# Feed forward that normalises the rows it gathers, and a shorter choice of experts

**Profiler page.** The page is one execution under the profiler, slowest core; times in us unless marked ns, Lnnn a source line. Parts: engine busy times, 40 slices in busy tenths (PEclk is TensorE's granted clock), DMA queues, the critical chain, the costliest instruction groups (busy, mean ns, idle before and its releaser), DMA issues. The chain is left out here.

```text
span 1926.8 us, 43575 instructions
## 1 busy us (share of the span) xinstructions
PE 1441.7 (75%) x11515; PEld 1131.4 (59%) x11515; DVE 1321.4 (69%) x4196; ACT 974.4 (51%) x2663; POOL 923.8 (48%) x992
## 2 busy tenths in 40 slices
PE   5635777767667677667676767785936999999997
PEld 4524666656566666556565656642934667666665
DVE  6545787878778888788878888769872455445445
ACT  4654666666666666667666667613651211221121
POOL 0275766666666676666666666033002432232211
PEclk9866888888888888888888888887557999999999
DMA  6353433333333343333333334051486632233300
GB/s 210 112 144 85 111 101 97 100 96 96 97 92 97 92 104 91 89 99 97 97 92 97 100 88 102 2 185 34 110 149 210 185 88 56 95 98 83 103 6 7
DMA packets 136386, 192.53 MB, mean 100 GB/s; under 512 B 53461, under 2 KB 103488, under 8 KB 136124
## 3 DMA queue, kind: packets, MB, share of 16 engines
q0 software_dynamic: 46400, 128.83, 25.0%
q1 hardware_dynamic: 89276, 62.03, 12.0%
q10 hardware_dynamic: 576, 0.39, 0.1%
HBM read 164.75 MB, written 35.61 MB: 104 GB/s over the span
## 5 line engine op out<-in xcount | busy, mean ns | idle before, releaser
L663 POOL DMA_INDIRECT G<-table,srcs x784 | 748.0, 954 | 371.5 <-issue 218.7
L809 PE MATMUL bank<-x_sb,oh 128*128 128x264 f32 x1968 | 528.1, 426 | 5.9 <-DVE acc L1048 3.8
L809 PEld LDWEIGHTS bank<-x_sb,oh 128*128 128x128 f32 x1968 | 410.7, 217 | 83.9 <-issue 6.5
L1025 DVE TENSOR_TENSOR x_sb<-G,bank 128x1024 f32<-128x1024 f32 x246 | 292.3, 1216 | 72.2 <-issue 67.4
L767 PE MATMUL bank<-ident,scm 128*96 128x128 f32 x82 | 24.5, 299 | 372.3 <-ACT scm L682 372.3
L1628 ACT ACTIVATE G<-bank,b1s 128x465 f32<-128x465 f32 (+1 forms) x128 | 85.7, 669 | 384.2 <-PE bank L1601 384.2
L720 ACT ACTIVATE dist<-iota_n,drel 128x128 bf16<-128x128 f32 x820 | 248.6, 396 | 0.0
L767 PEld LDWEIGHTS bank<-ident,scm 128*96 128x96 f32 x82 | 10.4, 127 | 378.2 <-issue 378.2
L1569 POOL DMA_INDIRECT out<-ohT,tabs x64 | 67.8, 1059 | 282.5 <-DVE ohT L1681 270.0
L704 ACT COPY ohT<-bank 128x768 bf16<-128x768 bf16 x164 | 123.1, 802 | 116.1 <-PE bank L778 116.1
L1048 DVE TENSOR_TENSOR acc<-acc,bank 128x264 f32 x246 | 105.0, 427 | 88.4 <-PE bank L809 80.1
(11 more groups left out here) (263 smaller groups left out, 2535.0 us busy)
## 6 DMA issues: line engine op xcount, KB each, us to landing
G<-table,srcs POOLq DMA_INDIRECT x784
acc<-in_L_ffn_w SPq DMA_DIRECT2D x8, 1024.0 KB, 7.6
table<-hrow SPq DMA_DIRECT2D x49, 132.0 KB, 1.7
rows_d<-G SPq DMA_DIRECT2D x7, 899.5 KB, 13.0
out<-rows_d SPq DMA_DIRECT2D x1, 6250.0 KB
rows_d<-acc SPq DMA_DIRECT2D x6, 1024.0 KB, 8.4
G<-in_x SPq DMA_DIRECT2D x3, 1664.0 KB, 17.0
w1f<-in_L_ffn_w SPq DMA_DIRECT2D x4, 1024.0 KB, 5.3
```

The source lines that it names most:

```text
L663: pool.indirect_dma_start(Gf2[:, o:o + ROW], None, table, bass.IndirectOffsetOnAxis(srcs[:, w * SUB + j:w * SUB + j + 1], 0)).then_inc(s_g ...
L809: mm = pe.matmul(bAG[(r + u) % 2][:, 0:ROW], oh[:, r % 2, j, :], W[:, j * ROW:(j + 1) * ROW], start=(s == 0), stop=(s == SUB - 1))
L1025: dve.tensor_tensor(W4[:, u * SUB:(u + 1) * SUB].rearrange("p s h g -> p (s h) g")[:, :, 0:HC], g, e.unsqueeze(2).to_broadcast([P, SUB * H ...
```

**Old kernel.**

| | us |
|---|---|
| time, median of 3 (lowest to highest) | 1932.93 (1927.35 to 1935.43) |
| profiled execution: its own time, its span | 1928.53, 1926.8 |
| busy TensorE, VectorE, ScalarE, GpSimd | 1441.7 (75%), 1321.4 (69%), 974.4 (51%), 923.8 (48%) |

**Task.**

```python
x = x + _L0_gnn_ref(_layernorm(x), edge_index, ...)      # graph attention, 100000 edges
x = x + _L0_ffn_ref(_layernorm(x)[None], ...)[0]

def _L0_ffn_ref(h, gate_w, gate_b, w1, b1, w2, b2):       # D 256, E 8, w1 256x1024, w2 1024x256
    C = max(1, math.ceil(1.25 * T / E))
    x = h.reshape(T, D)
    probs = softmax(x @ gate_w + gate_b)
    idx = argmax(probs); prb = probs[idx]
    pos = (cumsum(one_hot, axis=0) * one_hot).sum(-1) - 1
    kept = pos < C
    buf = zeros((E, C, D)).at[idx, where(kept, pos, C)].set(x, mode='drop')
    hmid = relu(einsum('ecd,edf->ecf', buf, w1) + b1)
    ybuf = einsum('ecf,efd->ecd', hmid, w2) + b2
    y_tok = ybuf[idx, minimum(pos, C - 1)] * (prb * kept)[:, None]
    return nan_to_num(y_tok, posinf=1e4, neginf=-1e4)
```

**Patch.**

`rows_d` keeps 260 values a row: the sum, the scale `rs`, the shift `nmr`, the probability and a zero. The normalised rows are neither computed nor stored in the second stage; one store of 16 bytes a row takes the four small values. In the third stage ScalarE normalises each gathered tile into `xnb`, with scale and shift read from the gathered row. GpSimd issues the first two gathers at the end of the second stage. In the choice, part of the logits' correction is done ahead, the counting matmuls read bf16, the slot is found with fewer operations, and the product by `pcol` is ScalarE's.

```diff
-    XR = 2 * D + 1
+    XR = D + 4
...
+            extra = Gf[:, 0:NB * 4].rearrange("p (t c) -> p t c", c=4)
...
 sp  (second stage)
-                sp.wait_ge(v_prb, 1)
-                for t0 in range(0, NB, GT):
...
-                    sp.wait_ge(w_n, t1)
-                    sp.dma_start(rows_d[t0 * P:t1 * P, D:XR]..., xn1[:, t0:t1, :]).then_inc(s_xst, 16)
+                sp.wait_ge(v_prb, 4)
+                sp.dma_start(rows_d[:, D:XR].rearrange("(t p) c -> p t c", p=P), extra[:, :, :]).then_inc(s_xst, 16)
+                sp.wait_ge(s_xst, 16 * NSTORE)
 pool
-                pool.iota(e8[:, :], [[1, NX]], base=0, channel_multiplier=0,
+                pool.iota(e8[:, :], [[SL, NX]], base=-FAR, channel_multiplier=0,
...
+                pool.wait_ge(v_ti, 1)
+                pool.wait_ge(s_xst, 16 * NSTORE)
+                for m in range(EARLY):
+                    pool.indirect_dma_start(xe[0][:, m, :], None, rows_d, bass.IndirectOffsetOnAxis(ti[:, m:m + 1], 0),
+                                            bounds_check=NB * P - 1, oob_is_err=False).then_inc(s_xe00, 16)
 act
-                for t in range(NORM_FIRST):
-                    norm_x1(t)
                 act.wait_ge(v_dl, 1)
                 act.activation(pe_, dl, ACT.Exp).then_inc(a_p, 1)
-                for t in range(NORM_FIRST, NB):
-                    norm_x1(t)
+                for h in range(2):
+                    t0, t1 = h * MH, min(NB, (h + 1) * MH)
+                    act.wait_ge(v_hi, 2 * h + 1)
+                    act.activation(mvt[:, t0:t1, 1, :], oh_hi[:, t0:t1, :], ACT.Copy, scale=pcol[:, 0:1]).then_inc(a_mv, 1)
 pe
-                pe.matmul(bank[4][:, 0:NE], tri[:, :], first..., start=True, stop=True)
-                pe.matmul(bank[5][:, 0:NE], ones[:, :], first..., start=True,
+                pe.matmul(bank[4][:, 0:NE], tri_b, first_b..., start=True, stop=True)
+                pe.matmul(bank[5][:, 0:NE], ones_b, first_b..., start=True,
 dve
+                dve.wait_ge(s_par, 32)
                 chained(dve.tensor_tensor(tot, over_e(nmr), over_t(cs), ALU.mult))
+                chained(dve.tensor_tensor(tot, tot, over_t(gb), ALU.add))
+                dve.wait_ge(w_l, NG)
+                chained(dve.tensor_tensor(L, bank[4]..., over_e(rs), ALU.mult))
                 chained(dve.tensor_tensor(L, L, tot, ALU.add))
-                chained(dve.tensor_tensor(L, L, over_t(gb), ALU.add))
...
+                dve.tensor_copy(extra[:, :, 0], rs[:, :]).then_inc(v_prb, 1)
+                dve.tensor_copy(extra[:, :, 1], nmr[:, :]).then_inc(v_prb, 1)
+                dve.memset(extra[:, :, 3], 0.0).then_inc(v_prb, 1)
...
-                chained(dve.tensor_tensor(fp, pos, first, ALU.mult), False)
-                chained(dve.tensor_tensor(fe, first, e8..., ALU.mult))
-                chained(dve.tensor_reduce(posf[:, :], fp, AX_X, ALU.add), False)
-                chained(dve.tensor_reduce(ef[:, :], fe, AX_X, ALU.add), False)
-                chained(dve.tensor_reduce(fsum[:, :], first, AX_X, ALU.add))
...
+                chained(dve.scalar_tensor_tensor(kept, pos, float(CAP), first_b, ALU.is_lt, ALU.mult), False)
+                chained(dve.tensor_tensor(spot, pos, e8..., ALU.add))
+                chained(dve.tensor_tensor(spot, spot, kept, ALU.mult))
+                chained(dve.tensor_reduce(sfar[:, :], spot, AX_X, ALU.add))
...
-                    chained(dve.tensor_scalar(mvt[:, t0:t1, 1, :], oh_hi[:, t0:t1, :], pcol[:, 0:1], None, ALU.mult))
 sp  (third stage)
-                sp.wait_ge(s_xe[0], 16 * MT)
+                sp.wait_ge(s_xe[0], 16 * (MT - EARLY))
                 sp.dma_start(out, rows_d[0:N, 0:D]).then_inc(s_oc, 16)
 pe
-                    pe.wait_ge(s_xe[r], 16 * MT * (n + 1))
                     for half in range(2):
+                        pe.wait_ge(k_x, 2 * t + half + 1)
...
-                                                  xe[r][:, c, D + k * P:D + (k + 1) * P], ident[:, :])
+                                                  xnb[r % 2][:, c, k * P:(k + 1) * P], ident[:, :])
 act
                 act.wait_ge(s_b, 32)
...
+                def norm(t, r, n):
+                    wait_for(act, m_t, t - 1)
+                    for m in range(MT):
+                        if m % (MT // 2) == 0:
+                            arrived(act, t, r, n, m)
+                            own(act, gate_act)
+                        o = act.activation(xnb[r % 2][:, m, :], xe[r][:, m, 0:D], ACT.Identity, scale=xe[r][:, m, D:D + 1],
+                                           bias=xe[r][:, m, D + 1:D + 2])
+                        if m % (MT // 2) == MT // 2 - 1:
+                            o.then_inc(k_x, 1)
...
-                slots(act, NI, 4, [(0, relu)])
+                RF = FC // 2 + 1
+                slots(act, NI, 4, [(1, relu(range(RF))), (0, norm), (1, relu(range(RF, FC)))])
```

More of the change, by code:

```diff
@@ L1064, in build @@
         ti = tabs[:, 0:NT]
+        CH = SL // 2
+        MT = CH // P
+        FETCH = 3
+        EARLY = MT // 2
+        oe = KD * F + FC * D
+        xe = [acc[:, oe + i * MT * XR:oe + (i + 1) * MT * XR].rearrange("p (m d) -> p m d", m=MT) for i in range(4)]
+        oe += 4 * MT * XR
+        xnb = [acc[:, oe + i * MT * D:oe + (i + 1) * MT * D].rearrange("p (m d) -> p m d", m=MT) for i in range(2)]
+        assert oe + 2 * MT * D <= NB * ROW
+        s_xe = [sem(f"s_xe{i}") for i in range(4)]
+        s_xe00 = sem("s_xe00")
         w1f = sb("w1f", [P, KD, F])
@@ L1097, in build @@
             xl = Gf[:, 0:NB * D].rearrange("p (t d) -> p t d", d=D)
-            xn1 = Gf[:, 0:NB * (D + 1)].rearrange("p (t d) -> p t d", d=D + 1)
+            extra = Gf[:, 0:NB * 4].rearrange("p (t c) -> p t c", c=4)
             lns, lnb = (ohTf[:, 2048 + i * D:2048 + (i + 1) * D] for i in range(2))
@@ L1106, in build @@
             L, dl, pe_, eq, used, first, tot, inc = (small(i) for i in range(8))
-            pos, fp, fe = (xf3[:, i * 512:i * 512 + NE].rearrange("p (t e) -> p t e", e=NX) for i in range(3))
+            pos, kept, spot = (xf3[:, i * 512:i * 512 + NE].rearrange("p (t e) -> p t e", e=NX) for i in range(3))
             o = 3 * 512
@@ L1114, in build @@
             o += NB * NT
-            assert o <= NB * D and NT == P // 2 and NB * (D + 1) <= PH * NJ * ROW
+            assert o <= NB * D and NT == P // 2
             lo_i = srcs[:, 2 * NT + P + 9 * NB:2 * NT + P + 10 * NB]
@@ L1121, in build @@
             tcol = sb3("tcol", [P, NB], BF16)
+            o = 2048 + 2 * D
+            first_b = ohTf[:, o:o + NE // 2].bitcast(BF16).rearrange("p (t e) -> p t e", e=NX)
+            o += NE // 2
+            tri_b, ones_b = (ohTf[:, o + i * P // 2:o + (i + 1) * P // 2].bitcast(BF16) for i in range(2))
+            o += P
+            assert o <= 12 * 2 * P and NE % 2 == 0
             pcol = sb3("pcol", [P, 1])
             empt, idf = (srcs[:, i * NT:(i + 1) * NT].bitcast(F32) for i in range(2))
-            mx, ssum, posf, ef, fsum, kept, slot, sfar = (srcs[:, 2 * NT + P + i * NB:2 * NT + P + (i + 1) * NB].bitcast(F32) for i in range(8))
+            mx, ssum, sfar = (srcs[:, 2 * NT + P + i * NB:2 * NT + P + (i + 1) * NB].bitcast(F32) for i in range(3))
             assert 2 * NT + P + 10 * NB <= NWIN * SUB
             acc_t = acc[:, :].rearrange("p (t g) -> p t g", g=ROW)
-            NORM_FIRST = 5
-            GT = 7
             sidx = srcs[:, 2 * NT + P + 8 * NB:2 * NT + P + 9 * NB]
@@ L1140, in build @@
             q_g, q_xl, q_m, q_x1, q_st = (sem3("q_" + n) for n in "g xl m x1 st".split())
-            w_n, w_t, w_tc, w_l, p_cs = (sem3(n) for n in "w_n w_t w_tc w_l p_cs".split())
+            w_t, w_tc, w_l, p_cs = (sem3(n) for n in "w_t w_tc w_l p_cs".split())
             s_ln = sem3("s_ln")
@@ L1144, in build @@
             s_xr = [sem3(f"s_xr{i}") for i in range(-(-NB // XT))]
-            v_first, p_cum, v_lo, v_hi, p_map, v_prb, s_xst = (
-                sem3(n) for n in ("v_first", "p_cum", "v_lo", "v_hi", "p_map", "v_prb", "s_xst"))
+            v_first, p_cum, v_lo, v_hi, p_map, v_prb, s_xst, v_ti, a_mv = (
+                sem3(n) for n in ("v_first", "p_cum", "v_lo", "v_hi", "p_map", "v_prb", "s_xst", "v_ti", "a_mv"))
             MH = -(-NB // 2)
+            NSTORE = -(-NB // 8) + 1
             v_nmr, v_dl = sem3("v_nmr"), sem3("v_dl")
@@ L1169, in _ @@
                 sp.dma_start(w2f[:, :, :], w2[0].rearrange("(c p) d -> p c d", p=P)).then_inc(s_wt[0], 16)
-                stores = 0
                 for t0 in range(0, NB, 8):
@@ L1174, in _ @@
                     sp.dma_start(rows_d[t0 * P:t1 * P, 0:D].rearrange("(t p) d -> p t d", p=P), acc_t[:, t0:t1, 0:D]).then_inc(s_xst, 16)
-                    stores += 1
-                sp.wait_ge(v_prb, 1)
-                for t0 in range(0, NB, GT):
-                    t1 = min(NB, t0 + GT)
-                    sp.wait_ge(w_n, t1)
[L1180 to L1183, removed]
+                sp.wait_ge(v_prb, 4)
```

(94 more changed lines are left out.)

**Estimate beforehand.** The prediction took a serial chain from the second pass's sums to the first expert matmul as the bound, then TensorE. First matmul 12 us earlier gave 1932.9 - 12, about 1921 us, range 1915.5 to 1927.

**Outcome.** About level: a run takes 0.32% less time than it did.

The changed kernel takes 1924.22 us (median of 20; 1918.77 to 1932.05) against 1930.34 us (median of 20) for the kernel before on the same chip: ratio 0.9968, 95% interval 0.9957 to 0.9979, or 6.1 us less. The profiled execution of the change took 1928.06 us, with a span of 1926.3, hardly less than the 1926.8 of before. From there to the end of the span it is 520.0 us before and 510.4 us after: 9.6 us less. The two operations that the change moved ahead of the mark hide next to nothing: from VectorE's reciprocal of the scales to the mark it is 1.95 us, before 1.82.

The account below looks back on a forecast made before the run.

Parts of the forecast that it names:

- That the stores opened the stage before: Before the third stage: choice ends at 1444.58, but waiting for stores of normalised rows delays the first gather to 1452.68.
- That the choice gets 5.8 us shorter: VectorE's choice of experts: fewer passes, bf16 counting matmuls and ScalarE's product put the slots at about 1438.8, 5.8 us earlier.
- That the small store stays off the path: Second stage's store: 6,272 packets of 16 bytes at 75 ns need 29 us, landing near 1441 at worst.
- That the third stage opens 0.5 us after the two early gathers: End of second stage: two gathers issued at about 1439 to 1441.5, the next stage opening near 1442.
- That the biases land 4.4 us after their issue: Third stage's opening: ScalarE's normalisation waits 4.4 us for biases, starting near 1447; first matmul at about 1451.
- That TensorE sets the pace after that: After the first expert matmul: 2 us of normalisation per item fit ScalarE's idle time, so the 12 us stay.
- The sum: Whole kernel: 1932.9 - 12 is about 1921 us, range 1915.5 to 1927; faster by over 0.5% had chance 0.7.
- the case that had a chance of 0.25: Whole kernel's time: within 0.5% of before, chance 0.25.

**Why the prediction was right in most of its path and too high in its gain.**

The main cause of the gain: the stage of the feed forward no longer opens with the landing of 49 blocks of normalised rows, and the chain that then sets the opening, the choice of experts, is 5.5 us shorter. From VectorE's first operation that reads the logits the first expert matmul comes after 47.5 us instead of 56.6. Of these 9.05 us, 3.9 come without the shorter choice, from the smaller store, the early gathers and the normalisation of gathered rows together (with the choice of before put back the first matmul came at 52.7 us). The other 5.1 are the shorter choice, which without the new store is worth nothing (alone, it brought the first matmul to 57.7 us).

- **That the stores opened the stage before** was right. With the shorter choice alone the slots were ready 5.1 us earlier, and every engine then waited 13.7 us, until the stores had landed; the first matmul came no earlier.
- **That the choice gets 5.8 us shorter** was nearly right: 5.5 us (37.6 to 32.1). The wait for the two counting matmuls fell from 3.07 to 0.93 us, as forecast; handing the product by the partition number to ScalarE gave 1.3 us (18.14 to 16.86 from the first comparison to the first step on the table), not 1.7. "Minimize op *count*, not sems", says the Trainium skill (VectorE: DVE Perf Modes, Rules for kernel authors) of chained VectorE operations; the trace agrees, as behind the positions one pass over 128x392 and three over 128x49 went, and that part fell from 3.22 to 2.27 us.
- **That the small store stays off the path** was right, with a bound much too high: 75 ns a packet had been taken from packets of about 1 KB, and packets of 16 bytes took 15 ns. The store landed 9.7 us after its issue, where the bound was 30 us. The Trainium skill (DMA: Bandwidth & Descriptors, Specifications) puts the smallest transfer that runs at line rate at 512 bytes; the trace agrees, with about 1 byte per ns on each DMA engine for the packets of 16 bytes and about 14 for those of 1 KB. That costs nothing here, as the store had 18 us to spare.
- **That the third stage opens 0.5 us after the two early gathers** was the step that failed. It had the stage open 3.2 us after the slots; SyncE started 5.4 us after them, 2.2 us after GpSimd had issued the second gather. GpSimd's closing instruction in the stage ended only at 1453.41, just after that gather had landed (about 1453.25), so the gathers that were to start early kept all engines in the old stage, and the biases and the other two gathers were issued only after it. Without any early gather that instruction took 0.06 us instead of 4.04, SyncE started 0.55 us after the slots and the first expert matmul came 2.75 us earlier. By the traces the early gathers, part of this change, are a loss; the measured times (0.9936 of before, 0.9911 to 0.996, against 0.9968, 0.9957 to 0.9979, for the change) agree but overlap.
- **That the biases land 4.4 us after their issue** and hold ScalarE was nearly right: 5.15 us. It was not the only thing that came late: with the biases loaded ahead the first matmul came 1.4 us earlier, then held by the third and fourth gather.
- **That TensorE sets the pace after that** was right. From the start of the first item's product by `w2` (1480.32) to that of the last item's (1901.78) it is 421.5 us, before 421.2, with 7.3 us more of ScalarE in every 110.
- **The sum** was too high. Forecast: 12 us, 1921 us (1915.5 to 1927), and a gain of over 0.5% as the likeliest case. Measured: 6.1 us by the medians (0.32%, the case that had a chance of 0.25) and, on another chip, 7.6. The time of 1924.22 us lies in the range because the range spans about 6 us to either side; the gain is half of what was forecast. Between the traces the changed part is worth 9.6 us, 0.8 of them from a sooner rise of the clock (the first 32 expert matmuls took 16.04 us instead of 16.86). The 3.3 us between the forecast first matmul (12.4 us earlier) and the measured one (9.05) are the late opening (2.2), the slower biases (0.75) and the choice (0.3). The rest, from 9.6 down to 6 or 7, doesn't show behind the first operation on the logits, where two traces of the change agree (510.4 and 510.7 us to the end). That leaves the attention part, the same code ahead of it, whose length goes with the granted clock in every trace. On that other chip the mean clock of the changed kernel was 0.8643 (11 executions) where 0.8637 of before (16) with 9 us less at half clock would give 0.8654; that shortfall is hardly more than its standard error of 0.0009.

Whether those executions had less clock by chance or through the change isn't settled. Three kernels that share the short choice disagree: without the new store it had a mean clock of 0.8604 (before 0.8628), in the changed kernel with the biases loaded ahead 0.8633 (before 0.8636), without early gathers 0.8660 in four executions (before 0.8628). Read at one clock (straight lines through each kernel's executions, at 0.865), the change gained 5.2 us on that other chip, with the biases loaded ahead 7.2, without early gathers 10.6. (A kernel with 9 us less at half clock has a mean clock 0.0017 higher by that alone, so by an estimate from these lines, 1.1 us per 0.001, this reading takes some 2 us from each gain.)

**What to carry to other kernels.**

Before work is started ahead of a stage's end, ask who then leaves the stage last: two gathers issued early kept the other engines and all other loads waiting until about when they landed, and cost 2.75 us more than they gave. A shorter chain is worth nothing while something else, here a store, ends later at the same meeting point: the choice counted only once the store was out of the way. Where the clock varies from run to run, measure a local change from a mark just ahead of it, and read the medians beside the mean clock of each run.

**What the runs showed of the hardware that was not expected.**

- GpSimd left the stage about 2.2 us after it had issued its last indirect gather (1451.47 to 1453.64, and 1449.25 to 1451.43 with the choice of before). Its closing DRAIN lasted 4.0 us in all four kernels with two early gathers and ended 0.1 to 0.2 us after the second had landed; without early gathers it took 0.06 us. With VectorE as the last to leave, SyncE's next load was issued 0.55 us after it.
- A store of 6,272 packets of 16 bytes took SyncE 0.36 us to issue and landed in 9.3 to 11.1 us in five traces; its packets took 13 to 20 ns each.
- The span's mean granted clock ranged from 0.856 to 0.869 over 20 executions of one kernel, and its time from 1932.05 to 1918.77 us with it, about 1 us for 0.001.
